# A four-part graph network on one core: counting one-hots of both sweeps made step by step, and register loads of the sum of values placed ahead

### What is the reference?

```python
# layer 0, the attention sweep
score = einsum("ehd,ehd->eh", K[src], Q[dst]) / sqrt(D_HEAD)
s = exp(clip(score, -5.0, 5.0))[:, :, None]
wV = segment_sum(V[src] * s, dst); z = segment_sum(s, dst)
# layer 1, the score sweep, then the softmax, then the sum of values
score = einsum("ehc,ehc->eh", q[dst], k[src]) / sqrt(OUT_C)
alpha = exp(score - segment_max(score, dst)[dst]) / denom[dst]
out = segment_sum(v[src] * alpha[:, :, None], dst)
# layers 2 and 3: sums of h[src] by dst, many times over
agg = segment_sum(h[src], dst)
```

### What does the change do?

In both sweeps the one-hot by_place is laid out as two buffers of four contiguous rows of 392, and each row is made by one `tensor_scalar` that compares a ramp with one value per partition. These values are copied to float32 ahead of the sweep. In the attention sweep by_lo and the first step's row are made in odd halves, and the other three rows in even halves; the loads of registers move too. In the sum of values two sets of registers take turns, the next half's registers are loaded ahead of their half, and the one-hot of a half is made in two instructions of 64 columns, with an addition between them.

```diff
 # attend
+        place = m.hits_left[:, 0:(AT_GROUPS + 1) * HALF]
+        ramp = m.small[:, 0:WIDE // 2].bitcast(F16)
+        by_place = ct.by_place.rearrange("p a n k -> p (a n k)").rearrange("p (a k n) -> p a k n", a=2, k=HALF)
+            def place_product(c, r, k, bank):
+                if k == 0:
+                    pe.wait_ge(ct.hot, c + 1)
+                wait(pe, ct.moved, c * HALF + k - 1)
+                pe.matmul(m.bank(bank, WIDE), ct.by_lo[:, r % 2, :, k], by_place[:, r % 2, k, :], start=True, stop=True).then_inc(ct.product, 1)
-                    count_product(pe, m, ct, c, r // 2, k, 2 + k % 2, 2)
+                    place_product(c, r // 2, k, 2 + k % 2)
+            def places(c, r, first, last):
+                for k in range(first, last):
+                    op = dve.tensor_scalar(by_place[:, r % 2, k, :], ramp, place[:, ds(c * HALF + k, 1)], None, ALU.is_equal)
+                return op
-                if not first:
-                    at = [dve.snap(x, min_val=0, max_val=BLOCKS - 1) for x in regs]
-                    to_count, of_count = ct.at(dve, count_regs[last % 2])
                 if odd:
+                    count_lo(dve, ct, c + 1, r // 2 + 1)
+                    places(c + 1, r // 2 + 1, 0, 1)
+                    ct.load_of(dve, count_regs[r // 2 % 2], c)
                     count_stored(dve, ct, c, r // 2)
                 else:
-                    count_hot(dve, ct, c + 1, r // 2 + 1)
+                    places(c, r // 2, 1, HALF).then_inc(ct.hot, 1)
                     ct.load_to(dve, count_regs[r // 2 % 2], c)
-                    ct.load_of(dve, count_regs[r // 2 % 2], c)
+                if not first:
+                    to_count, of_count = ct.at(dve, count_regs[last % 2])
                 dve.wait_ge(q_ready, j + 1)
                 dve.wait_ge(gathered[r], before + 64 * i + 64)
                 dve.tensor_tensor(prod, rows[:, :, 0:D],
                                   m.bank(6 + h).rearrange("p (k n) -> p k n", k=HALF), ALU.mult).then_inc(multiplied, 1)
+                if not first:
+                    at = load_blocks(dve, regs, m, (j - 1) * HALF)
...
-                dve.load(regs, m.block[0:1, ds(j * HALF, HALF)])
 # score (its place_product and places as above, all four steps at once)
-                    count_product(pe, m, ct, j + AT_GROUPS, r, k, k, HALF)
+                    place_product(j + AT_GROUPS, r, k)
-                count_place(dve, ct, c + 1, r + 1).then_inc(ct.hot, 1)
+                places(c + 1, r + 1).then_inc(ct.hot, 1)
 # sum_values
+            def load(j, r):
+                dve.load(sets[r % 2], m.block[0:1, ds(j * HALF, HALF)])
-            def one_hots(j, r):
-                wait(dve, hit_ready, j - 3)
-                dve.tensor_tensor(hit16[:, r], ct.fours[:, 0:P, :], copies(local16[:, ds(j * HALF, HALF)], 1, P),
-                                  ALU.is_equal).then_inc(hot, 1)
+            def one_hots(j, r, n):
+                op = dve.tensor_tensor(hit16[:, r, n], ct.fours[:, n, :], copies(local16[:, ds(j * HALF, HALF)], 1, P // 2), ALU.is_equal)
+                if n.stop == P:
+                    op.then_inc(hot, 1)
 # a half of sum_values after the change (low and high are the two halves of the columns)
+                if not first:
+                    at = blocks_of(sets[r % 2])
                 wait(dve, used, j - 1)
                 dve.wait_ge(read[r], 16 * i + 16)
                 weigh(j, r, slice(0, 2))
-                at = load_blocks(dve, regs, m, (j - 2) * HALF)
                 add(j - 2, back, 0, at)
                 weigh(j, r, slice(2, 4)).then_inc(weighted, 1)
                 add(j - 2, back, 1, at)
-                one_hots(j + 1, (r + 1) % 4)
+                wait(dve, hit_ready, j - 2)
+                one_hots(j + 1, (r + 1) % 4, low)
                 add(j - 2, back, 2, at)
+                one_hots(j + 1, (r + 1) % 4, high)
+                load(j - 1, r + 1)
                 add(j - 2, back, 3, at)
```

More of the change, by code:

```diff
@@ L188, in shared @@
         self.ident16 = hits[:, half + COLS // 2:half + COLS // 2 + P // 2].bitcast(BF16)
+        self.hits_left = hits[:, half + COLS // 2 + P // 2:]
         self.used = 0
@@ L633, in attend @@
     with Phase(nc, "at0", "used added hit_ready turned copied q_ready multiplied "
-               "reduced clipped weights_ready weighted ones_in narrowed converted", m.gathered4) as (
+               "reduced clipped weights_ready weighted ones_in narrowed converted laid", m.gathered4) as (
             block, used, added, hit_ready, turned, copied, q_ready, multiplied,
-            reduced, clipped, weights_ready, weighted, ones_in, narrowed, converted, *gathered):
+            reduced, clipped, weights_ready, weighted, ones_in, narrowed, converted, laid, *gathered):
         before = m.gathered4_before
@@ L800, in half @@
                                   copies(m.msg[:, h, :, D:D + H0], 3, C0), ALU.mult).then_inc(weighted, 1)
-                dve.load(regs, m.block[0:1, ds(j * HALF, HALF)])
             hits16(dve, m, ct, 0, 0).then_inc(hit_ready, 1)
             hits16(dve, m, ct, 1, HALF).then_inc(hit_ready, 1)
-            count_hot(dve, ct, 0, 0)
+            count_lo(dve, ct, 0, 0)
+            dve.tensor_copy(place, ct.place[:, 0:(AT_GROUPS + 1) * HALF]).then_inc(laid, 1)
+            dve.tensor_copy(ramp, ct.fours[:, :, 0]).then_inc(laid, 1)
+            dve.wait_ge(laid, 2)
+            places(0, 0, 0, 1)
             half(0, 0, 0, 0, 0, True)
@@ L811, in _ @@
                     half(i, RINGS * i + r, r % 2, r, RINGS // 2 * i + r // 2)
+            places(AT_GROUPS, AT_GROUPS, 1, HALF).then_inc(ct.hot, 1)
             to_count, of_count = ct.at(dve, count_regs[(AT_GROUPS - 1) % 2])
@@ L823, in score @@
 def score(nc, m, ct, adj, table, edge_values):
-    with Phase(nc, "sc1", "free hit_ready turned copied q_ready multiplied reduced "
+    with Phase(nc, "sc1", "free hit_ready turned copied q_ready multiplied reduced laid "
                + " ".join(f"kept{r}" for r in range(RINGS)), m.gathered4) as (
-            block, free, hit_ready, turned, copied, q_ready, multiplied, reduced, *kept_gathered):
+            block, free, hit_ready, turned, copied, q_ready, multiplied, reduced, laid, *kept_gathered):
         before = m.gathered4_before
@@ L831, in score @@
         kept, gathered = kept_gathered[:RINGS], kept_gathered[RINGS:]
+        place = m.sums[:, SC:SC + WCOLS]
+        ramp = m.sums[:, SC + WCOLS:SC + WCOLS + WIDE // 2].bitcast(F16)
+        by_place = ct.by_place.rearrange("p a n k -> p (a n k)").rearrange("p (a k n) -> p a k n", a=2, k=HALF)
         @block.gpsimd
@@ L863, in _, with place_product @@
             regs = registers(nc, pe, "sc1pe")
+            def place_product(c, r, k):
+                if k == 0:
+                    pe.wait_ge(ct.hot, c + 1)
+                wait(pe, ct.moved, c * HALF + k - HALF + 1)
+                pe.matmul(m.bank(k, WIDE), ct.by_lo[:, r % 2, :, k], by_place[:, r % 2, k, :], start=True, stop=True).then_inc(ct.product, 1)
             def turn(j, r):
@@ L918, in _, with places @@
             sets = [registers(nc, dve, f"sc1ct{k}", 2 * HALF) for k in range(2)]
+            def places(c, r):
+                for k in range(HALF):
+                    op = dve.tensor_scalar(by_place[:, r % 2, k, :], ramp, place[:, ds(c * HALF + k, 1)], None, ALU.is_equal)
+                return op
             def half(i, j, r):
@@ L949, in half @@
                                   m.prod[:, :].rearrange("p (n c) -> p n c", c=C1), AX.X, ALU.add).then_inc(reduced, 1)
+            dve.tensor_copy(place, ct.place[:, :]).then_inc(laid, 1)
+            dve.tensor_copy(ramp, ct.fours[:, :, 0]).then_inc(laid, 1)
+            dve.wait_ge(laid, 2)
             hits16(dve, m, ct, 0, 0).then_inc(hit_ready, 1)
@@ L959, in _ @@
             last = AT_GROUPS + SC_GROUPS - 1
+            count_place(dve, ct, last + 1, last + 1).then_inc(laid, 1)
             to, of = ct.at(dve, sets[1])
@@ L1024, in _, with blocks_of @@
         def _(dve):
-            regs = registers(nc, dve, "va1")
+            sets = [registers(nc, dve, f"va1{k}") for k in range(2)]
+            def blocks_of(regs):
+                return [dve.snap(x, min_val=0, max_val=BLOCKS - 1) for x in regs]
+            def load(j, r):
+                dve.load(sets[r % 2], m.block[0:1, ds(j * HALF, HALF)])
             def add(j, r, k, at):
@@ L1037, in weigh @@
                     copies(m.weight[:, ds(first * H1, 2 * H1)].rearrange("p (k n) -> p k n", n=H1), 3, C1), ALU.mult)
-            def one_hots(j, r):
-                wait(dve, hit_ready, j - 3)
-                dve.tensor_tensor(hit16[:, r], ct.fours[:, 0:P, :], copies(local16[:, ds(j * HALF, HALF)], 1, P),
-                                  ALU.is_equal).then_inc(hot, 1)
+            def one_hots(j, r, n):
```

(35 more changed lines are left out.)

### What does the profiler show before the change?

One profiled execution on the slowest core, in us unless ns is written; L12 is line 12 of the kernel. 1 busy time (PEld: TensorE's weight loads), 2 busy tenths in 40 slices (PEclk: granted clock), 3 DMA queues, 4 the chain that ended last, 5 costly groups with the idle time before them and its releaser, 6 DMA issues. The chain is left out here.

```text
span 6755.5 us, 100930 instructions
## 1 busy us (share of the span) xinstructions
PE 4604.4 (68%) x23624; PEld 3823.5 (57%) x23625; DVE 3842.1 (57%) x9031; ACT 2210.7 (33%) x4021; POOL 2604.4 (39%) x2513
## 2 busy tenths in 40 slices
PE   5455555555554555555555466629999999999997
PEld 2344444444322333333321356529999999999987
DVE  5466666666444555555577777775444466444443
ACT  0123222223212333333345133324444444334432
POOL 0355555555005665656610000004444444334432
PEclk7777777777676677767765666659999999999999
DMA  0333333333124555555531133323333344333332
GB/s 19 113 88 88 88 87 89 89 89 88 35 63 127 150 149 147 150 147 151 149 98 62 35 97 98 93 88 142 145 143 146 146 168 166 112 110 139 140 132 78
DMA packets 543183, 750.58 MB, mean 111 GB/s; under 512 B 57967, under 2 KB 441966, under 8 KB 542734
## 3 DMA queue, kind: packets, MB, share of 16 engines
q1 hardware_dynamic: 461182, 521.35, 23.0%
q0 software_dynamic: 81552, 224.63, 12.2%
HBM read 584.36 MB, written 161.41 MB: 110 GB/s over the span
## 5 line engine op out<-in xcount | busy, mean ns | idle before, releaser
L556 POOL DMA_INDIRECT arena<-table_kv,arena x1664 | 1642.3, 987 | 1395.9 <-DVE arena L798 459.8
L2155 PE MATMUL ps<-moving,parts 128*128 128x384 f32 (+1 forms) x11662 | 2015.6, 331 | 36.8 <-ACT moving L2217 20.4
L2155 PEld LDWEIGHTS ps<-moving,parts 128*128 128x128 f32 x11662 | 1949.1, 188 | 70.5 <-ACT moving L2217 29.3
L2096 POOL CAST moving<-counts 128x1152 fp32r<-128x1152 uint8 (+1 forms) x420 | 477.5, 1137 | 1730.6 <-DVE counts L2230 1123.3
L319 ACT ACTIVATE counted<-ps 128x392 uint8<-128x392 f32 x1568 | 678.5, 502 | 672.6 <-PE ps L310 316.0
L310 PE MATMUL ps<-by_place,by_lo 128*128 128x392 bf16 x1568 | 641.8, 525 | 275.5 <-DVE by_place L274 121.4
L2096 POOL CAST moving<-big 128x1152 fp32r<-128x1152 uint8 (+1 forms) x413 | 469.3, 1136 | 607.7 <-PE ps L2155 607.7
L666 PE MATMUL ps<-arena 128*128 128x137 f32 x1664 | 361.2, 380 | 496.3 <-DVE arena L798 474.3
L574 PEld LDWEIGHTS ps<-arena 128*128 128x128 bf16 x1680 | 147.5, 126 | 846.0 <-DVE arena L568 477.7
L574 PE MATMUL ps<-arena 128*128 128x128 bf16 x1680 | 212.4, 264 | 606.6 <-DVE arena L568 431.5
L666 PEld LDWEIGHTS ps<-arena 128*128 128x128 f32 x1664 | 311.2, 269 | 526.1 <-ACT arena L711 262.4
(11 more groups left out here) (291 smaller groups left out, 5453.6 us busy)
## 6 DMA issues: line engine op xcount, KB each, us to landing
counts<-adjacency SPq DMA_DIRECT2D x53, 2352.0 KB, 8.6
big<-adjacency SPq DMA_DIRECT2D x52, 2352.0 KB, 8.5
adjacency<-slots SPq DMA_DIRECT2D x784, 98.0 KB
edge_values<-arena SPq DMA_DIRECT2D x208, 256.0 KB
arena<-edge_values SPq DMA_DIRECT2D x208, 256.0 KB, 3.1
arena<-table_kv,arena POOLq DMA_INDIRECT x1664
big<-table_norm SPq DMA_DIRECT2D x60, 192.0 KB, 5.7
big<-adjacency SPq DMA_DIRECT2D x7, 1568.0 KB, 6.7
```

Source lines behind the costliest of these rows:

```text
L556: pool.indirect_dma_start(m.ring4[r][:, k * 2 * D:(k + 1) * 2 * D], None, table, bass.IndirectOffsetOnAxis(m.src[:, j * HALF + k:j * HALF ...
L2096: pool.tensor_copy(to, of).then_inc(by_pool, 1)
L2155: mm = pe.matmul(m.bank(g % 2, n * P), d.parts[SOURCE[u]][:, s + q, t_, :], moving[:, q * n * P:(q + 1) * n * P], start=(s + q == 0 and t_ ...
```

### What were the times without the change?

| what | value |
|---|---|
| time, median of 3 runs | 6751.26 us |
| the profiled execution's own time | 6757.41 us |
| its span | 6755.5 us |
| granted TensorE clock, mean | 0.791 |

### What was predicted before the run?

The prediction took VectorE to pace both sweeps. Gains of 25 + 45 + 30 + 60 us less 50 us for longer code made 110 us, so 6640 us, 1.6% faster, range 6560 to 6735 us.

### Faster or slower?

Slower: a run takes 0.61% more time than it did.

The changed kernel took 6792.33 us (median of 8 runs, 6788.11 to 6795.52), the kernel before 6751.18 us (8 runs): 1.0061 times the time, 95% interval 1.0051 to 1.0072. It is slower by 41 us; the forecast was 111 us faster.

The account below looks back on a forecast made before the run.

Parts of the forecast that it names:

- VectorE paces the steady stretches: Both sweeps: VectorE sets the pace; attention halves of about 5.2 us average 7.2 us, with 404.5 us of unnamed standing.
- 25 + 30 us of expected gain: Attention sweep: 25 us from cheaper one-hot steps in 104 groups, 30 us from filling VectorE's wait for products in odd halves.
- 131 packets of the instruction queue, hence 131 stands, one fetch each: Attention sweep: VectorE's 130 unnamed stands, 404.5 us, were each read as one fetch of loop code, from 131 instruction packets.
- A step costs 0.17 us, four 0.68 instead of 0.9 us: One-hots of both sweeps: four contiguous steps replace the wide one, gaining about 25 us in attention and 45 us in score.
- expected 45 us: Score sweep: gain from making the one-hot in four cheaper steps in each of 208 groups.
- 5% and 8% more code, 20 and 30 us: Attention and score loops: three more instructions a group lengthen the code, costing 20 and 30 us more standing at 3.1 us a stop.
- The matmul from contiguous columns frees TensorE time off the path: Both sweeps: a step's matmul may halve, freeing some 250 us of TensorE, little of it on the path.
- In odd attention halves the wait for products is filled: Attention sweep: by_lo and one step fill part of VectorE's 77.7 us wait for the products, gaining 30 us.
- Sum of values 60 us: Sum of values: early register loads and split one-hots remove most unnamed waits (73.3 and 19.4 us), less 15 us: 60 us.
- The other side: Both sweeps: one packet more each pass (155 us) and a lower TensorE clock, near 6790 us; slower by over 0.3% given 0.09.

### Why was the prediction wrong?

**The main cause, in one sentence.** The change is slower because the score sweep takes 57 us more (1400.4 to 1457.4 us): its one wide one-hot became four instructions, and with the whole sweep put back into the changed kernel it takes 1371.7 us and the kernel 6699.48 instead of 6792.33 us. These are 86 us and not 57 because the change also moved VectorE's code to where its loops do not stop at the branch: the kernel before with its code moved and nothing else took 1374.5 us for the same sweep. Matmuls from contiguous columns have no part in it (1385.0 us with them beside the old one-hot, 1456.5 us without them beside the new steps).

**What it is about the four instructions that costs.** Two things, each tried alone. They bring three instructions with their address work a half, 310 records of VectorE (entries of the trace) in a pass of eight halves for 262: three compares of two columns added to the old sweep, with the wide one-hot left alone, cost 63 us (1371.7 to 1434.8). And they take the wide instruction away: made a quarter as wide, with as many instructions, it costs 51 us (to 1422.8), though VectorE is busy 0.5 us a half less. The two do not simply add: in the change they make 86 us together, and with the wide instruction already gone the other three steps cost only 28 us (1429.0 us with one step of four, 1457.4 with four). The second is clean, the first is not: the three compares also kept VectorE busy 57 us and GpSimd 40 us longer, so that it is the number of instructions which costs there is argued and not shown.

**Why less work did not help.** GpSimd issues its gathers in bursts, mostly of eight, and then waits for a free buffer. Late in each burst VectorE's sequencer, which handles registers, waits and loads ahead of the engine, crawls at 0.7 us a record or stands, until the gathers' packets end. That the gathers cause it is shown in the attention sweep: with two of four gathers a half it takes 1004.1 instead of 1513.3 us and no such stand is left. In the changed score sweep the second multiplication of a burst of eight misses the time ahead of the crawl (it comes 10.1 us into the burst in the median, in none of 96 bursts within 7 us; before, in 39 of 60), ring buffers come free late, and 96 of 100 bursts have eight gathers, with 3.9 us of idle GpSimd behind each. In the kernel before 64 of 102 have eight. That the wide instruction helps by holding gathers back (each of the 38 gathers over 1.3 us ran beside one), so that the crawl comes later, fits the kernels measured: with it, and no compares added, 58 to 69 of 86 to 103 bursts have eight, without it 96 to 98 of 100 or 101. But no run holds gathers back by other means, so it is argued and not shown, and held gathers alone do not make a sweep short: with the three compares added 136 were held, the most of all, and it took 1434.8 us. What in the sequencer is slowed by gathers is open.

Point by point:

- *"VectorE paces the steady stretches" and its stands are a surcharge that stays.* Failed, and this is the step on which the rest hung. VectorE's unnamed stands were read as separate events of about 3.1 us each. They end with the gathers, and burst and stand together set the pace: two halves of the attention sweep take 14.3 us in the median before, after, and with three of four steps left out, which gained 2 us more. The 25 + 30 us of expected gain came out as 0 (1513.4 and 1513.3 us), and as a loss of 13 us against the kernel before with its code moved (1500.4 us), which like the changed one has no stop at the loop's branch.
- *131 packets of the instruction queue, hence 131 stands, one fetch each.* Failed. The two counts were alike by chance. After the change the packets fell to 11 and the unnamed waits at the additions rose from 81 to 100. Only the stop at the loop's branch went with the packets: 3.44 us (median) at 24 of 25 passes of the attention loop before, with 5 packets each, and both gone when 64 small instructions ahead moved the code, which gained 13 and 26 us in the two sweeps. The Trainium skill, page "Runtime: NRT & Kernel Launch", section "Instruction fetch mechanics", says that a taken branch whose target is out of the fetched window has to wait for a fetch; by that rule a stop belongs to the branch alone, and the trace agrees with the 3.44 us there and the 0.28 us after the move.
- *A step costs 0.17 us, four 0.68 instead of 0.9 us.* Mis-sized: a step took 0.23 us to the next start and four of them 0.94, where the wide one took 0.89. VectorE's busy time in the score sweep rose from 772.9 to 788.5 us. The expected 45 us were a loss of 57.
- *5% and 8% more code, 20 and 30 us.* The direction was right, the mechanism not: the packets fell instead of rising. VectorE's records grew more than that, by 9% and 18% (291 to 317 and 262 to 310 a pass), and three small instructions more a half cost 63 us when added to the old score sweep.
- *The matmul from contiguous columns frees TensorE time off the path.* Right that it is off the path: 1385.0 against 1388.4 us. Two of them took 0.86 us at the lower and 0.52 us at the higher clock, where two of before took 0.86 to 0.88 us at either; TensorE was granted 0.66 instead of 0.70 in the score sweep.
- *In odd attention halves the wait for products is filled.* Right in itself, 77.7 to 36.3 us, and worth nothing, as the first point says.
- *Sum of values 60 us.* Right in kind, too large: 24 us in the changed kernel, 35 us alone. The unnamed wait before the additions fell from 73.3 to 47.5 us only and the one before the weighing from 19.4 to 17.2 us, and the wait for the products there rose from 10.6 to 18.7 us.
- *The other side: one more packet each pass and a lower clock, 6790 us.* The time fits by luck and the reason does not; there were fewer packets, not more, and the lower clock of the score sweep (0.66 for 0.70) cost nothing that these runs show.

### What carries over to other kernels?

Where two engines stop each other in turn, read the length of the cycle before counting gains: list GpSimd's bursts and what each waits for, and ask which stretch lies between the end of a stand and the next release; only that stretch is worth shortening. Where a sequencer crawls beside gathers, busy time is a poor measure of what an instruction is worth: here one wide instruction beat four quick ones that are about as fast in sum, and even beat itself made a quarter as wide. And a count that matches another count (131 packets, 130 stands) is a guess until something moves one of them alone.

### What did the runs show of the hardware?

- Under a dense burst of gathers issued by GpSimd (eight, 1.25 us apart) VectorE's sequencer slows to 0.7 us or more a record, and in the attention sweep resumes 0.24 us (median) behind the last packet. With bursts of two no register record of it took over 0.6 us. ScalarE and TensorE show none of that length in those stretches, and the sum of values, which has no gathers from GpSimd, has no such stand.
- In the unchanged score sweep a gather that overlapped a 128x1568 `tensor_tensor` with both inputs in SBUF took 1.14 us in the mean and up to 2.4 us, the others 0.96 us; all 38 over 1.3 us were of that kind.
- A loop of 291 records of VectorE cost 3.44 us (median) at its branch and 5 instruction packets of 8 KB a pass, or neither, when 64 instructions ahead of it moved it.
- A `tensor_scalar` of 128x392 from float16 to bfloat16 took 0.32 us, and the next started 0.23 us after its start.
